# Attention products in a fused self-attention kernel: stationary tiles of 128x64 cut to 128x32

**Profiler page.** The page is one execution under the profiler, slowest core; times in us unless marked ns, Lnnn a source line. Parts: engine busy times, 40 slices in busy tenths (PEclk is TensorE's granted clock), DMA queues, the critical chain, the costliest instruction groups (busy, mean ns, idle before and its releaser), DMA issues.

```text
span 452.3 us, 21905 instructions
## 1 busy us (share of the span) xinstructions
PE 422.8 (93%) x8571; PEld 401.1 (89%) x8571; DVE 385.7 (85%) x1039; ACT 321.4 (71%) x742; POOL 277.9 (61%) x335
## 2 busy tenths in 40 slices
PE   3886989998999999999999999999999999999874
PEld 1786889997999999999999999999999999999763
DVE  5887799987699998989899999989898999998851
ACT  3351568776578788787778787878777787877672
POOL 3134377675466676666766767766666676676651
PEclk9998899998899999999999999999999999999895
DMA  7724151222022222221221222222212211112111
GB/s 219 285 66 150 27 163 30 74 75 75 12 60 72 71 71 71 71 70 49 61 60 44 71 71 71 71 71 71 64 53 61 56 28 48 48 51 51 50 48 46
DMA packets 38461, 32.86 MB, mean 73 GB/s; under 512 B 3279, under 2 KB 37278, under 8 KB 38046
## 3 DMA queue, kind: packets, MB, share of 16 engines
q1 hardware_dynamic: 38422, 32.43, 25.2%
q10 hardware_dynamic: 8, 0.00, 0.0%
HBM read 15.12 MB, written 8.39 MB: 52 GB/s over the span
## 4 chain that ended last, share of the span: by engine, by line
PE 86%; DVE 5%; issue 4%; POOL 2%; ACT 1%; DMA 1%; POOLq 0%; DVEq 0%; ACTq 0%
PE proj L971 21%; PE av_ps L1035 14%; PE s_all L1021 12%; PE s_all L1012 10%; PE proj L995 10%; PE proj L1063 10%; PE proj L963 4%; PE proj L1046 3%; PE proj L991 2%; DVE scores L805 1%; DVE q_blocks L792 1%; DVE score_max L815 1%; PE av_ps L1124 1%; PE s_all L1079 1%; DMA x_all<-in_x 1%
## 5 line engine op out<-in xcount | busy, mean ns | idle before, releaser
L402 POOL TENSOR_TENSOR scores<-scores,score_max 128x512 f32<-128x512 f32 x128 | 133.8, 1046 | 54.4 <-DVE score_max L815 53.2
L805 DVE TENSOR_TENSOR scores<-s_all,mask_bias 128x512 f32<-128x512 f32 x128 | 84.8, 683 | 27.5 <-PE s_all L1012 25.3
L815 DVE TENSOR_REDUCE score_max<-scores 128x8 f32<-128x512 f32 x128 | 87.1, 681 | 2.2
L545 ACT ACTIVATE h_half<-proj,shift,gain 128x64 f32<-128x64 f32 x256 | 79.3, 415 | 2.1 <-PE proj L1046 2.1
L1035 PEld LDWEIGHTS av_ps<-v_blocks,probs_T 128*64 128x64 f32 x2048 | 64.2, 140 | 10.1 <-issue 10.0
L1035 PE MATMUL av_ps<-v_blocks,probs_T 128*64 128x34 f32 x2048 | 68.4, 227 | 4.3 <-issue 4.1
L534 ACT ACTIVATE probs_T<-s_all 128x512 f32<-128x512 f32 x128 | 69.7, 603 | 2.5 <-PE s_all L1021 2.4
L1021 PE MATMUL s_all<-ident,scores 128*128 128x128 f32 x512 | 68.2, 277 | 1.7 <-DVE scores L805 1.5
L410 POOL TENSOR_TENSOR h_lo<-h_silu,h_hi 128x512 fp32r<-128x512 f32 x32 | 40.9, 1277 | 32.9 <-ACT h_hi L555 32.9
L1021 PEld LDWEIGHTS s_all<-ident,scores 128*128 128x128 f32 x512 | 58.7, 143 | 2.6 <-POOL scores L402 2.6
L395 POOL TENSOR_TENSOR ln_rstd<-ln_var,minus_half 128x2 f32<-128x2 f32 x32 | 25.7, 804 | 54.2 <-DVE ln_var L854 54.2
(11 more groups left out here) (102 smaller groups left out, 877.1 us busy)
## 6 DMA issues: line engine op xcount, KB each, us to landing
v_blocks<-v_stage SPq DMA_DIRECT2D x128, 68.0 KB, 2.1
x_all<-in_x SPq DMA_DIRECT2D x32, 256.0 KB, 3.0
out_dram<-x_all SPq DMA_DIRECT2D x32, 256.0 KB, 2.2
mask_bias<-in_mask_BxS_ff SPq DMA_DIRECT2D x3, 1280.0 KB, 8.1
w_emb<-in_L_cond_emb_w SPq DMA_DIRECT2D x1, 1024.0 KB, 8.4
probs_T<-in_L_cond_q_w SPq DMA_DIRECT2D x1, 256.0 KB, 3.0
probs_T<-in_L_cond_k_w SPq DMA_DIRECT2D x1, 256.0 KB, 4.1
probs_T<-in_L_cond_v_w SPq DMA_DIRECT2D x1, 256.0 KB, 4.3
```

The lines of the kernel that those rows point to most:

```text
L402: pool.tensor_tensor(scores[:, b, :, :], scores[:, b, :, :], score_max[:, b, :].rearrange("p (j o) -> p j o", o=1).broadcast_to((P, J, N)) ...
L545: last = nc.scalar.activation(h_half[:, c, b, :], y_ps[:, c * UT + b * N:c * UT + (b + 1) * N], ACT.Identity, scale=gain[:, c, bass.ds(u * ...
L805: nc.vector.tensor_tensor(scores[:, b, :, :].rearrange("p (x g) m -> p x g m", g=C), s_all[:, :].rearrange("p (x b g m) -> p b x g m", x=H ...
L815: nc.vector.tensor_reduce(score_max[:, b, :], scores[:, b, :, :], AX.X, ALU.max)\
```

**Starting point.**

| | before |
|---|---|
| median of 3 runs | 453.67 us (452.07 to 455.81) |
| profiled execution, its own time | 454.1 us |
| its span in the profile | 452.3 us |
| mean granted TensorE clock | 0.968 |
| PE busy | 422.8 us (93%), 8571 matmul records |
| PE weight loads busy | 401.1 us (89%) |
| DVE busy | 385.7 us (85%) |
| ACT busy | 321.4 us (71%) |
| POOL busy | 277.9 us (61%) |

**Task.**

```python
xn = layer_norm(x, norm_w, norm_b)
q = (xn @ q_w + q_b).reshape(Bx, Tx, H, -1)
k = (xn @ k_w + k_b).reshape(Bx, Tx, H, -1)
att = jnp.einsum('bnhl,bmhl->bnmh', q, k)
mask = src_mask.reshape(Bx, 1, Tx, 1)
att = att + (1.0 - mask) * -1000000.0
att = jax.nn.softmax(att, axis=2)
v = ((xn @ v_w + v_b) * src_mask[:, :, None]).reshape(Bx, Tx, H, -1)
y = jnp.einsum('bnmh,bmhl->bnhl', att, v).reshape(Bx, Tx, Dx)
e = jax.nn.silu(emb) @ emb_w + emb_b
scale, shift = jnp.split(e[:, None, :], 2, axis=2)
h = layer_norm(y, sb_norm_w, sb_norm_b) * (1.0 + scale) + shift
h = jax.nn.silu(h) @ out_w + out_b
return x + h
```

**Modification.** Each matmul of the attention products is cut in two along the query tokens. Its stationary operand then has 32 columns in place of 64 and its output 32 partitions in place of 64, so that four column tiles of the array take part in place of two. The moving operand is the same 34 columns, now read by two matmuls. A unit has 64 of these matmuls in place of 32, that is 128 records in place of 64. The order of pairs of heads, the semaphores and all other engines' programs stay as they are.

```diff
                 for j in range(J):
-                    for b2 in range(2):
-                        last = nc.tensor.matmul(av_ps[t][64 * b2:64 * b2 + 64, j * VW:(j + 1) * VW],
-                                                probs_T[:, t, j, b2 * N:(b2 + 1) * N], v_blocks[p][:, t, b2, :, j, :],
-                                                start=True, stop=True)
+                    for rows in range(0, P, 32):
+                        last = nc.tensor.matmul(av_ps[t][rows:rows + 32, j * VW:(j + 1) * VW],
+                                                probs_T[:, t, j, rows:rows + 32],
+                                                v_blocks[p][:, t, rows // N, :, j, :], start=True, stop=True)
                 last.then_inc(av_done, 1)
```

**After the run.** Run time went up by 1.3%.

The changed kernel took 459.67 us (median of 4 runs, 459.06 to 459.92), against 453.24 us for the kernel before. The ratio is 1.0132 with a 95% interval of 1.0087 to 1.0177, so it is 6.4 us slower. The profiled execution took 459.06 us, with a span of 457.3 us.

What follows compares the result with a forecast made beforehand. The prediction took TensorE to bound the kernel, with attention products held by their weight loads. It added 32 x 0.28 = 9 us to 453.7 us for 462.7, said as 462 us, with a range of 438 to 490 us.

Steps and rivals of the forecast that it cites:

- TensorE bounds the kernel ... so a change of their time goes into the end once per unit: Whole kernel: TensorE holds 86% of the chain of waits, so a change in attention-product time counts 32 times.
- I take the products to be held by their weight loads: Attention products: weight loads, busy 64.2 us, nearly all the line's time, set their pace; 0.28 us more per unit.
- The strongest alternative: Attention products: waits within one tile hold records; four tiles overlap better, 128 records at 11.9 ns; faster by over 1%: 0.27.
- Saving in the alternative: Attention products at 1.52 us for 128 records save 0.47 us per unit, 15 us in all, giving 439 us.
- The bad case: Attention products: streaming doesn't overlap between column tiles, so 128 records at 31 ns cost 62 us, giving 516 us.
- 462 us, 438 to 490 us, slower: Whole kernel: forecast time, range and sign, with chance 0.60 for slower by over 1%.
- The sum's +9 us: Attention products over all units: 32 x 0.28 us, added to 453.7 us.

**Why the prediction was right in its range and wrong in its steps.**

The prediction said 462 us, within 438 to 490 us; the changed kernel took 459.67 us against 453.24 us. It came near by luck, as the steps show.

The main cause of the slowdown of 6.4 us: outside its loop the kernel runs code once, and PE stops there at fixed places of its program while nothing in the profile holds it up. The change gives PE 128 records instead of 64 per unit, and with it the stops before attention products grew from 4.1 to 16.1 us; two new stops, of 2.2 us in the scores and of 3.8 us in the products, fell beside a 1280 KB load, and the granted clock was 0.50 behind them, so that this one turn took 21.91 us instead of 12.58 us. Part of it was made up in turns 1 and 6, where the profiled kernel before had lost more at a clock of 0.50. With the new tiles only in the eight units outside the loop the kernel took 459.70 us, the same as the fully changed one at 459.67 us; with them only in the 24 units inside, 451.12 us, within its interval of the kernel before. With two mask loads moved out of the way the changed kernel took 450.12 us, 1.5 us from the kernel before with the same move.

- **"TensorE bounds the kernel ... so a change of their time goes into the end once per unit"**: wrong, and the first step that failed. This step said that PE's time alone sets the end. In the looped turns PE's products became 0.43 us shorter and the turn only 0.01 us (12.477 to 12.463 us). A ring from the scores through VectorE's masking and q_blocks back to PE is as long as the turn. With this ring shortened (maxima over 16 of 64 keys) the turn was 11.99 us with the new tiles and 12.42 us with the old ones. The trace before already held the sign, in the two lines below this list: VectorE's q_blocks records ended at 267.63 us and the first matmul that needs them began at 267.73, with no idle time written beside it. PE looked like the only limit, with 86% of the chain, because it had no visible gap; the second limit of equal length didn't show in this chain.
- **"I take the products to be held by their weight loads" (0.28 us more per unit)**: wrong in size and in sign. No run shows the 0.28 us: a record took 12.2 ns and the 128 took 1.56 us, against 1.99 us for 64 before, so 0.43 us less. The guess read the weight loads' 64.2 us of busy time as what the products take. Yet the scores' tiles, 32 rows by 64 columns, load as many columns at 11.9 ns per record, and this row stood beside it. Streaming doesn't set the 31 ns either: in a kernel padded with matmuls of the 64-column form with one streamed column, a group of both took 30 ns per record. The strongest alternative, records at the scores' rate of 11.9 ns, was the one that came true for the products.
- **Saving in the alternative (15 us, 439 us)**: 0.43 us per looped turn came, but not the 15 us, for the reason in the first point, and no term of the sum stood for code that is executed once. The bad case (128 records at 31 ns each) adds 63 us and not the 62 us of the text; it didn't come.
- **462 us, 438 to 490 us, slower**: the time lies within the range and on the forecast side, but by luck, since it came another way. The sum's +9 us were 32 times +0.28 us of matmul time. What happened is no change in turns 7 to 28 (-0.3 us in all), +4.9 us in turns 1 to 6, +1.3 us in turns 29 and 30, and -1.1 us in the tail.
- **Code as the cause of the stops** rests on five facts. The stops stand in the middle of a group of matmuls, while PE waits for operands only ahead of the first record of a half's 64. They stand at fixed places: up to turn 4 the changed kernel stopped before its records 472, 724, 851, 1103 and 1481, which lie whole multiples of some 126 records apart; the kernel before stopped at 472 too, and one padded with extra 64-column matmuls outside the loop, without a 32-column tile, at 472 and 724. In the changed kernel's loop PE stops in the products for 1.26 us at 118 us, in the first pass, and from the second pass on this group takes 1.56 us. The queue that carries instructions moved 27 packets where it moved 21 (0.44 MB and 0.34 MB). And the stops before the products shrank when two 1280 KB loads were moved away, from 16.1 to 9.0 us in the changed kernel and from 4.1 to 0.9 us in the kernel before. Which packet ended which stop the trace doesn't tell, so that PE waited for its code is inferred from these facts.

VectorE's q_blocks and the first matmul that needs them, in the kernel before:

```profile
266.23 1.40 DVE L792 SCALAR_TENSOR_TENSOR q_blocks<-proj,head_rows,q_bias_blocks 128x512 f32<-128x512 f32 x2
267.73 0.36 PE L991 MATMUL proj<-v_bias,v_bias_ones 128*128 128x256 f32 x1
```

The first pass through the loop on PE in the changed kernel (start us, us, engine, line, operation, and idle time before):

```profile
116.41 0.70 PE L1035 MATMUL av_ps<-v_blocks,probs_T 128*32 128x34 f32 x57
118.38 1.05 PE L1035 MATMUL av_ps<-v_blocks,probs_T 128*32 128x34 f32 x71 [1.26 <-issue]
```

The first pass takes from 116.41 to 119.35 us, 2.94 us for the 128 records that later take 1.56 us. Outside the loop the groups of the new tiles were slower even where no mask load ran: in turns 3, 29 and 30, at a granted clock of 1.00, they took 2.82, 2.66 and 2.48 us, where the 64 records of the kernel before took 1.99 us each time.

**What to carry to other kernels.**

Before an engine's saving is counted once per turn, look for a record of another engine that ends just before the next dependent group starts, as q_blocks did here at 267.63 us, 0.10 us before the matmul: PE's 12.42 us and the ring's 12.46 to 12.48 us stood in the chain as 86% PE and 5% DVE. Count a change's instructions apart from its work, and weigh them in the turns that are executed only once: here the 512 more records of the new tiles outside the loop took the stops before the products from 4.1 to 15.8 us, and 512 of padding at 30 ns each left them at 3.2 us. Try issuing large loads that run beside such turns earlier: here moving two of 1280 KB gained 4.4 us in the kernel before and 9.5 us in the changed one.

**What the runs showed of the hardware.**

- A load and matmul pair of the 128x32 form went through in 12.2 ns, and of the 128x64 form in 31.1 ns; the 32x64 form of the scores took 11.9 ns. With one streamed column in half of its matmuls and 34 in the others the 128x64 form still took 30 ns. Whether the number of tiles in turn (2, 4, 8) or the loaded columns make this difference wasn't separated, but 64 loaded columns alone don't make the 31.1 ns, as the scores' form loads 64 too.
- Two stops of PE, 2.2 and 3.8 us long, were followed by 5.6 us at a granted clock of 0.50 (63.3 to 68.9 us). The projections there took 5.29 us instead of 2.95 us, so the low clock added at least 2.3 us to the 6.0 us of stops.
- PE's stop for nothing visible in the same group of products of unit 1 (turn 2) went from none with the mask loads moved early to 3.8 us with a 1280 KB load under way.
- In code that ran for the first time PE stopped at the same records of its program in different kernels, 252, 127, 252 and 378 records apart (each record has a load of its own). The kernel padded with 64-column matmuls and the changed one both stopped before record 724, for 2.27 and 2.20 us.
